# Input standardisation and the spreading of inverse sums: from VectorE to GpSimd

## Chip, cores and metric

One core of a Trainium2 chip (NeuronCore) runs the whole program in one launch. The metric is device time in microseconds, the median of the runs of a kernel. All times below are of the kernel before the change unless said otherwise.

## The reference, cut to what matters

The input x has 16 sequences of 512 rows with 256 features, float32. Four layers follow each other, each with a residual: a masked attention ("first attention"), a feed-forward layer with blockwise FP4 rounding, a second attention of another kind, and the same feed-forward layer again.

```python
def _layernorm(x, axis=-1, eps=1e-05):
    m = jnp.mean(x, axis=axis, keepdims=True)
    v = jnp.var(x, axis=axis, keepdims=True)
    return (x - m) / jnp.sqrt(v + eps)
...
    x = x + _L0_attn_a_ref(_layernorm(x, axis=-1), L0_attn_a_Wq, L0_attn_a_Wk, L0_attn_a_Wv, L0_attn_a_Wo)
```

Only this line is touched. The first attention has 16 heads of 16 features: scores from Q and K, a mask (one pattern for the first 8 heads, another for the last 8), a softmax over the keys, the product with V, and an output projection.

## The kernel before, in words

The first attention is the function `attention_a`. Each engine has its own instruction stream, which it runs strictly in order, and engines meet through counting semaphores (`wait_ge`, `then_inc`). `bodies` (L63) lays out one body per sequence: body 0 ("first"), bodies 1 to 14 ("middle"), body 15 ("last"), and a short tail. All sequences stay in SBUF (`xs`), loaded one by one by SyncE's queue (`load`, L222): in body s the queue issues the load of sequence s + 2.

A body has 16 slots (n = 0 to 15), a slot four heads (j = 0 to 3). The main chain of a head goes through three engines: TensorE computes scores into one of four PSUM banks (`score_head`, L500, rows L509 and L511); VectorE adds the mask and takes the row's extreme value (`mask_max`, L348, row L355); ScalarE takes the exponential and the row's sum (`exps`, L431, row L436). One slot later TensorE transposes the result (`turn_head`, L515, row L520) and VectorE or ScalarE copies it out of PSUM (`move_turned`, L359 on VectorE, row L364, and L440 on ScalarE, row L445); another slot later TensorE multiplies it with V (`weigh`, L523, row L535). A score bank is free for the next slot's head j only when `mask_max` has read it.

Between these run side jobs, one per slot, which share one PSUM bank (`side`) and so follow each other strictly. `a_side_jobs` (L47) says which slot has which: R1 in slot 0, V1 in 1, y0 and y1 in 2 and 3, xT0 and xT1 in 4 and 5, Q0, K0 in 6, 7, R0 in 8, V0, Q1, K1 later. TensorE does a side job at the end of its slot (`do_side`, L468); VectorE or ScalarE takes the result away one slot later.

- xT0, xT1 (row L476) transpose the standardised input `xh` of the next sequence; Q, K and V (rows L480, L484) are made from it. They wait for `s_xh`.
- y0, y1 (row L496) are the output projection of the sequence before; VectorE adds them to `xs` (L344).
- R0, R1 (row L489) transpose `rec`, the inverse softmax sums spread over 16 columns per head, for heads 0 to 7 and 8 to 15. ScalarE copies the result (L427) and VectorE scales the attention output with it (`move_out`, L373).

What the change concerns is work that VectorE does between these:

- `statistics` (L299): four `bn_stats` (L302), four `bn_aggr` (L306) and one add (L308) for sequence s + 1, at the end of slot 1 of body s.
- GpSimd raises the variances to the power -0.5 (`rstd_of`, L288, row L290). In this stage it does nothing else after the first 15 us, in which it clears buffers.
- `normalise` (L311): four `tensor_scalar` (L314) write `xh` of sequence s + 1, at the end of slot 2.
- `reciprocals` (L366): the reciprocal of the sums (L368), a wait for it, and the copy (L371) that spreads each of the 32 values over 16 columns of `rec`. It stands behind `mask_max` of head 1 in slot 8 for R0, and in slot 0 of the next body for R1.

Of the kernel before, what the change touches and what calls it, by code (L numbers as in the profile page):

```python
# [7 lines left out]
ALU = mybir.AluOpType  # L8
# [15 lines left out]
def wait(eng, sem, value):  # L24

    if not isinstance(value, int) or value > 0:
        eng.wait_ge(sem, value)
# [9 lines left out]
A_FAR = 16  # L37
A_REST = A_FAR + A_NEAR
A_NARROW = A_REST + P
A_WIDE = P + (TILES - 1) * A_NARROW  # L40
A_SIDE_FRONT = ["xT0", "xT1", "Q0", "K0", "V0", "Q1", "K1"]

# [29 lines left out]
def attention_a(nc, s_passed, xs, ident, consts, x_in, w_q, w_k, w_v, w_o, masks):  # L72
    front = len(A_SIDE_FRONT)
    ctx = ExitStack()
    with ctx:
        def sb(name, shape, dt=FP32):
            return ctx.enter_context(nc.sbuf_tensor("a_" + name, shape, dt))
# [4 lines left out]
        def sem(name):  # L82
            return ctx.enter_context(nc.semaphore("a_" + name))
# [5 lines left out]
        mask = sb("mask", [P, SEQ + P + (TILES - 1) * A_NARROW])  # L89
        stats = sb("stats", [P, TILES, 6])  # L90
        mv = sb("mv", [P, TILES, 2])
        vare = sb("vare", [P, TILES])
        rstd = sb("rstd", [P, TILES])
        xh = sb("xh", [P, TILES, H])
# [12 lines left out]
        inv_sums = sb("inv_sums", [P, TILES, 8])  # L107
        rec = sb("rec", [P, 2, TILES, P])
# [9 lines left out]
        s_x = sem("x_loaded")  # L118
        s_w = sem("weights_loaded")
        s_zero = sem("padding_zeroed")  # L120
        s_ln = sem("ln_statistics")
        s_var = sem("variance_ready")
        s_rstd = sem("rstd_ready")
        s_xh = sem("xh_ready")
        s_job = sem("side_ready")
        s_free = sem("side_free")
# [10 lines left out]
        s_inv = sem("inverse_sums_ready")  # L137
# [142 lines left out]
        @block.gpsimd  # L280
        def _(pool):
            pool.memset(vb[:], 0.0).then_inc(s_zero, 1)
            pool.memset(stack_q[:].bitcast(FP32), 0.0).then_inc(s_zero, 1)
            pool.memset(stack_k[:].bitcast(FP32), 0.0).then_inc(s_zero, 1)
            pool.memset(wide_k[:].bitcast(FP32), 0.0).then_inc(s_zero, 1)
            pool.memset(v_rest[:], 0.0).then_inc(s_zero, 1)

            def rstd_of(s):  # L288
                pool.wait_ge(s_var, s + 1)
                pool.tensor_tensor(out=rstd[:], in0=vare[:], in1=consts[:, 0:TILES],  # L290
                                   op=ALU.pow).then_inc(s_rstd, 1)

            rstd_of(0)
            for s in range(1, SEQS):
                rstd_of(s)

        @block.vector
        def _(dve):
            def statistics(s):  # L299
                wait(dve, s_x, (s + 1) * 16)  # L300
                for t in range(TILES):
                    dve.bn_stats(out=stats[:, t, :], in_=x_tile(xs, s, t)).then_inc(s_ln, 1)  # L302
                dve.wait_ge(s_ln, s * 9 + 4)
                dve.sem_inc(s_passed, 1)
                for t in range(TILES):
                    dve.bn_aggr(out=mv[:, t, :], in_=stats[:, t, :]).then_inc(s_ln, 1)  # L306
                dve.wait_ge(s_ln, s * 9 + 8)
                dve.tensor_scalar(out=vare[:], in0=mv[:, :, 1], scalar1=LN_EPS, scalar2=None,  # L308
                                  op0=ALU.add).then_inc(s_var, 1)

            def normalise(s):  # L311
                dve.wait_ge(s_rstd, s + 1)
                for t in range(TILES):
                    dve.tensor_scalar(out=xh[:, t, :], in0=x_tile(xs, s, t), scalar1=mv[:, t, 0:1],  # L314
                                      scalar2=rstd[:, t:t + 1], op0=ALU.subtract, op1=ALU.mult)\
                       .then_inc(s_xh, 1)
                dve.sem_inc(s_ln, 1)

            def move_side(s, order, job):
                k = job_index(s, order, job)  # L320
# [44 lines left out]

            def reciprocals(s, c):  # L366
                dve.wait_ge(s_prob, s * 64 + 32 * c + 32)
                dve.reciprocal(out=inv_sums[:], in_=sums[:, c, :, :]).then_inc(s_inv, 1)  # L368
                dve.wait_ge(s_inv, 2 * s + c + 1)
                src = inv_sums[:].rearrange("p t h -> p (t h)").unsqueeze(2).to_broadcast([P, 8 * TILES, 16])  # L370
                dve.tensor_copy(rec[:, c, :, :].rearrange("p t (h d) -> p (t h) d", d=16), src).then_inc(s_rec, 1)  # L371

            def move_out(s, c):  # L373
                dve.wait_ge(s_rsb, s * 2 + c + 1)
# [3 lines left out]
            def body(s, kind):  # L378
                jobs, order = a_side_jobs(kind)
                for n in slots(kind):  # L380
                    turned_group = behind(s, n, 1, kind)
                    for j in range(4):
                        if kind != "tail":
                            mask_max(s, n, j)
                        if j in (0, 2) and turned_group:
                            move_turned(*turned_group, j)
                        if j == 1 and n == 8:
                            reciprocals(s, 0)
                        if j == 1 and n == 0 and kind != "first":
                            reciprocals(s - 1, 1)  # L390
                        job = jobs.get(n - 1, "-")
                        if j != (2 if job[0] in "QKR" else 1):
                            continue
                        if job[0] == "R":
                            move_out(sequence(s, job), int(job[1]))
                        elif job[0] in "QKVy" or job == "xT1":
                            move_side(s, order, job)
                    if n == 1 and kind in ("first", "middle"):
                        statistics(s + 1)
                    if n == 2 and kind in ("first", "middle"):  # L400
                        normalise(s + 1)

            dve.wait_ge(s_w, 5 * 16)
            statistics(0)
            normalise(0)
            for job in ("xT1", "Q0", "K0", "V0", "Q1", "K1"):
                move_side(None, None, job)
            bodies(dve, body)
# [1784 lines left out]
```

## Time and profile before

| what | value |
|---|---|
| time, median of 3 runs | 3568.77 us (3567.9 to 3569.11) |
| span of the profiled execution, first to last instruction | 3544.7 us |
| TensorE busy over the span | 3052.4 us (86%) |
| VectorE busy | 2796.0 us (79%) |
| ScalarE busy | 2188.0 us (62%) |
| GpSimd busy | 1119.2 us (32%) |
| first attention, within the span | from 0 to about 1057 us |

The profiled execution gives its span and no device time of its own beside it; the median of the runs is 24.1 us longer than that span, which is time before the first and after the last instruction. The profile calls TensorE PE (its weight loads PEld), VectorE DVE, ScalarE ACT, GpSimd POOL and SyncE SP; a suffix q marks an engine's instruction queue. In a timeline a line has the start, the time that it covers, engine, source line, operation, output <- inputs and shape, how often it occurs in a row, and in square brackets the idle time of that engine just before it with what ended it. Matmul ends are modelled, so matmuls of different lines overlap a little in the rows.

### The profile page before, as it was taken

To read this page: it belongs to the slowest core of one execution; us is meant where nothing else is said; L and a number is where in the kernel's file an instruction comes from. 1 tells how busy PE (TensorE), PEld (TensorE's weight loads), DVE (VectorE), ACT (ScalarE), POOL (GpSimd) and SP (SyncE) were. 2 spreads that over 40 slices of the span, in tenths; PEclk is the share of its full clock that TensorE was granted. 3 is DMA by queue.
4 is the path that set the end of the run, shared out by engine and by line. 5 is a ranking of instruction groups with operands and counts; after the bars stand their busy time and mean duration, and the time that the engine had idled before them with its cause. 6 is when DMAs were issued, how large, how long until landed. Compare 5 with 4: busy or idle time off the path is not lost. (4 is left out here: it accounts for less than half of the span.)

```text
span 3544.7 us, 69866 instructions
## 1 busy us (share of the span) xinstructions
PE 3052.4 (86%) x23640; PEld 2351.6 (66%) x23640; DVE 2796.0 (79%) x7241; ACT 2188.0 (62%) x5392; POOL 1119.2 (32%) x665
## 2 busy tenths in 40 slices
PE   5898888988886999995888888888888886799998
PEld 3666666666655888884555556556555554788888
DVE  4777777767767999992788888888888886799997
ACT  3777777777762434441777878777777785344443
POOL 1000000000004555553124444433333343455554
PEclk9999999999996999997899989999999997899999
DMA  5354453534422000001344444344434443111000
GB/s 91 51 75 65 61 76 50 75 65 62 72 37 106 13 19 19 19 19 30 48 63 69 64 73 69 60 63 70 66 60 70 68 61 83 42 37 34 28 31 25
DMA packets 134180, 193.96 MB, mean 55 GB/s; under 512 B 15126, under 2 KB 81558, under 8 KB 133142
## 3 DMA queue, kind: packets, MB, share of 16 engines
q1 hardware_dynamic: 133830, 189.49, 31.3%
q8 instruction: 196, 3.21, 0.4%
q14 instruction: 154, 1.26, 0.2%
HBM read 45.65 MB, written 28.84 MB: 21 GB/s over the span
## 5 line engine op out<-in xcount | busy, mean ns | idle before, releaser
L436 ACT ACTIVATE a_probs<-a_probs,a_negmax 128x176 f32<-128x176 f32 (+4 forms) x1024 | 502.4, 491 | 261.0 <-DVE a_negmax L355 257.2
L355 DVE CUSTOM_DVE_ANT_0 a_probs<-a_mask,a_score 128x176 f32<-128x176 f32 (+4 forms) x1024 | 403.6, 399 | 254.5 <-PE a_score L511 116.6
L520 PE MATMUL a_turned<-ident,a_probs 128*128 128x128 f32 (+1 forms) x2176 | 405.2, 280 | 60.3 <-DVE a_pT L364 32.8
L1752 DVE CUSTOM_DVE_ANT_0 b_u<-b_u,b_score 128x512 f32<-128x512 f32 x512 | 340.3, 680 | 129.7 <-PE b_score L2007 128.3
L1877 ACT ACTIVATE b_u<-b_u,b_negmax 128x512 f32<-128x512 f32 x512 | 367.1, 717 | 107.0 <-DVE b_negmax L1752 105.4
L1281 PE MATMUL f_y_bank<-f_wdT,f_hqT 128*128 128x256 f32 x1536 | 357.0, 382 | 40.7 <-ACT f_hqT L1220 37.7
L1744 DVE SCALAR_TENSOR_TENSOR b_u<-b_u,b_score 128x1024 f32<-128x1024 f32 x256 | 309.6, 1214 | 92.1 <-ACT b_u L1870 89.6
L1870 ACT ACTIVATE b_u<-b_score 128x1024 f32<-128x1024 f32 x256 | 262.2, 1025 | 159.8 <-PE b_score L1997 159.3
L1281 PEld LDWEIGHTS f_y_bank<-f_wdT,f_hqT 128*128 128x128 f32 x1536 | 284.6, 190 | 89.6 <-issue 56.5
L2016 PE MATMUL b_turned<-ident,b_u 128*128 128x128 f32 x2048 | 318.1, 280 | 24.1 <-DVE b_pT L1758 18.9
L520 PEld LDWEIGHTS a_turned<-ident,a_probs 128*128 128x128 f32 (+1 forms) x2176 | 237.3, 134 | 136.1 <-ACT a_probs L436 61.5
L1213 ACT ACTIVATE f_h_mag<-f_hu 128x704 f32<-128x704 f32 x128 | 100.9, 789 | 341.8 <-POOL f_hu L1096 341.8
L2016 PEld LDWEIGHTS b_turned<-ident,b_u 128*128 128x128 f32 x2048 | 247.0, 144 | 95.6 <-issue 61.8
L1104 POOL TENSOR_TENSOR f_hq<-f_h_mark,f_nscale 128x704 f32<-128x704 f32 x128 | 177.7, 1388 | 404.4 <-DVE f_h_mark L1162 399.6
L290 POOL TENSOR_TENSOR a_rstd<-a_vare,consts 128x4 f32<-128x4 f32 x16 | 16.1, 1008 | 907.1 <-DVE a_vare L308 907.1
L2007 PE MATMUL b_score<-b_stack 96*128 96x512 f32 x512 | 270.9, 544 | 19.8 <-DVE b_u L1744 19.7
L1264 PE MATMUL f_gate<-f_wguT,f_xqT 128*128 128x352 f32 x1536 | 284.7, 335 | 0.0
L1264 PE MATMUL f_up<-f_wguT,f_xqT 128*128 128x352 f32 x1536 | 277.6, 330 | 0.0
L1264 PEld LDWEIGHTS f_gate<-f_wguT,f_xqT 128*128 128x128 f32 x1536 | 250.4, 193 | 0.1
L1264 PEld LDWEIGHTS f_up<-f_wguT,f_xqT 128*128 128x128 f32 x1536 | 244.8, 189 | 0.0
L364 DVE COPY a_pT<-a_turned 128x256 f32<-128x256 f32 (+3 forms) x512 | 223.5, 437 | 3.4 <-PE a_turned L520 1.2
L1997 PE MATMUL b_score<-b_units 96*128 96x512 f16 x512 | 159.1, 393 | 63.0 <-DVE b_u L1744 50.3
(237 smaller groups left out, 7037.0 us busy)
## 6 DMA issues: line engine op xcount, KB each, us to landing
b_stack<-b_part SPq DMA_DIRECT2D x192, 256.0 KB, 8.1
a_stack_q<-a_part SPq DMA_DIRECT2D x192, 128.0 KB, 4.5
a_wide_k<-a_part SPq DMA_DIRECT2D x96, 164.0 KB, 7.8
a_stack_k<-a_part SPq DMA_DIRECT2D x96, 128.0 KB, 4.6
xs<-in_x_dram SPq DMA_DIRECT2D x16, 512.0 KB, 10.6
x_before_b<-xs SPq DMA_DIRECT2D x16, 512.0 KB, 2.9
b_xin<-x_before_b SPq DMA_DIRECT2D x16, 512.0 KB, 12.3
b_xres<-x_before_b SPq DMA_DIRECT2D x16, 512.0 KB, 3.8
```

Of the source, the lines that this page charges most:

```text
L355: dve.tensor_tensor_reduce(out=probs[:, n % 2, j, 0:keys(n)], in0=mask_of(n), in1=score[j][:, 0:keys(n)], scale=-1.0, scalar=3.0e38, op0=A ...
L364: dve.tensor_copy(pT[:, n % 2, j, 0:t, :], turned[0][:, 0:t, :]).then_inc(s_mv_v, 1)
L436: act.activation(probs[:, n % 2, j, 0:keys(n)], probs[:, n % 2, j, 0:keys(n)], ACT.Exp, bias=negmax[:, n, j:j + 1], scale=-1.0, accum_out= ...
L520: m = nc.tensor.transpose(turned[j % 2][0:rows, u, :], chunk(n, probs[:, n % 2, j, :], u), ident[:])
L1264: m = mm(dst[:, a, 0:HALF], xqT[:, i, k, t * P:(t + 1) * P], wguT[:, j, k, at:at + HALF], start=p == 0, stop=p == len(products) - 1)
L1281: m = mm(y_bank[:, 0:H], hqT[:, t % 2, c * P:(c + 1) * P], wdT[:, c, :], start=c == 0, stop=c == IC - 1)
L1744: dve.scalar_tensor_tensor(out=u[:, g, d, :], in0=u[:, g, d, :], scalar=10.0, in1=score[:, d, :], op0=ALU.add, op1=ALU.mult).then_inc(s_u, 1)
L1752: dve.tensor_tensor_reduce(out=u[:, n, j, :], in0=u[:, n, j, :], in1=score[:, j, :], scale=-0.05, scalar=3.0e38, op0=ALU.add, op1=ALU.min, ...
L1870: act.activation(u[:, g, d, :], score[:, d, :], ACT.Sin, scale=PI_IN).then_inc(s_sin, 1)
L1877: act.activation(u[:, n, j, :], u[:, n, j, :], ACT.Exp, bias=negmax[:, n, j:j + 1], scale=-1.0, accum_out=sums[:, c, t, j:j + 1]).then_inc ...
L2007: mm(score[:, j, :], stack[0:96, 0, c, j, t * P:(t + 1) * P], stack[0:96, 1, c, j, :], start=True, stop=True).then_inc(s_score, 1)
L2016: m = nc.tensor.transpose(turned[j % 2][:, t, :], u[:, n, j, t * P:(t + 1) * P], ident[:])
```

## The change

GpSimd standardises the input of sequences 1 to 15, and does the spreading copy; VectorE keeps sequence 0 (`standard_first`) and the reciprocals.

```diff
-            def rstd_of(s):
-                pool.wait_ge(s_var, s + 1)
-                pool.tensor_tensor(out=rstd[:], in0=vare[:], in1=consts[:, 0:TILES],
-                                   op=ALU.pow).then_inc(s_rstd, 1)
...
+            def summed(src, out, done):
+
+                width = H // 2
+                while width:
+                    to = out.unsqueeze(2) if width == 1 else square[:, :, 0:width]
+                    pool.tensor_tensor(out=to, in0=src[:, :, 0:width], in1=src[:, :, width:2 * width],
+                                       op=ALU.add).then_inc(s_ln, 1)
+                    done += 1
+                    pool.wait_ge(s_ln, done)
+                    src, width = square, width // 2
+                return done
+
+            def standard(s):
+
+                pool.wait_ge(s_x, 16 * (s + 1))
+                before = None if s == 1 else s - 2
+                pool.wait_ge(s_free, job_index(before, a_side_jobs("first" if s == 2 else "middle")[1], "xT1") + 1)
+                done = summed(xs[:, s, :, :], nmean[:], LN_STEPS * (s - 1))
+                pool.tensor_scalar(out=nmean[:], in0=nmean[:], scalar1=-1.0 / H, scalar2=None, op0=ALU.mult).then_inc(s_ln, 1)
+                pool.wait_ge(s_ln, done + 1)
+                for t in range(TILES):
+                    m = pool.tensor_scalar(out=xh[:, t, :], in0=x_tile(xs, s, t), scalar1=nmean[:, t:t + 1], scalar2=None,
+                                           op0=ALU.add)
+                m.then_inc(s_ln, 1)
+                pool.wait_ge(s_ln, done + 2)
+                pool.tensor_tensor(out=square[:], in0=xh[:], in1=xh[:], op=ALU.mult).then_inc(s_ln, 1)
+                pool.wait_ge(s_ln, done + 3)
+                done = summed(square, vare[:], done + 3)
+                pool.tensor_scalar(out=vare[:], in0=vare[:], scalar1=1.0 / H, scalar2=LN_EPS, op0=ALU.mult,
+                                   op1=ALU.add).then_inc(s_ln, 1)
+                pool.wait_ge(s_ln, done + 1)
+                pool.tensor_tensor(out=rstd[:], in0=vare[:], in1=consts[:, 0:TILES], op=ALU.pow).then_inc(s_ln, 1)
+                pool.wait_ge(s_ln, done + 2)
+                for t in range(TILES):
+                    pool.tensor_scalar(out=xh[:, t, :], in0=xh[:, t, :], scalar1=rstd[:, t:t + 1], scalar2=None,
+                                       op0=ALU.mult).then_inc(s_xh, 1)
+
+            def spread_sums(s, c):
+
+                if s > 0:
+                    at = s - 1 + c
+                    kind = {0: "first", SEQS - 1: "last"}.get(at, "middle")
+                    pool.wait_ge(s_free, job_index(at, a_side_jobs(kind)[1], f"R{c}") + 1)
+                pool.wait_ge(s_inv, 2 * s + c + 1)
+                src = inv_sums[:].rearrange("p t h -> p (t h)").unsqueeze(2).to_broadcast([P, 8 * TILES, 16])
+                pool.tensor_copy(rec[:, c, :, :].rearrange("p t (h d) -> p (t h) d", d=16), src).then_inc(s_rec, 1)
+
+            pool.wait_ge(s_first, 2 * TILES + 1)
+            pool.tensor_tensor(out=rstd[:], in0=vare[:], in1=consts[:, 0:TILES], op=ALU.pow).then_inc(s_rstd, 1)
+            standard(1)
+            for s in range(SEQS):
+                spread_sums(s, 0)
+                if s + 2 < SEQS:
+                    standard(s + 2)
+                spread_sums(s, 1)
...
             def reciprocals(s, c):
                 dve.wait_ge(s_prob, s * 64 + 32 * c + 32)
+                wait(dve, s_rec, 2 * s + c)
                 dve.reciprocal(out=inv_sums[:], in_=sums[:, c, :, :]).then_inc(s_inv, 1)
-                dve.wait_ge(s_inv, 2 * s + c + 1)
-                src = inv_sums[:].rearrange("p t h -> p (t h)").unsqueeze(2).to_broadcast([P, 8 * TILES, 16])
-                dve.tensor_copy(rec[:, c, :, :].rearrange("p t (h d) -> p (t h) d", d=16), src).then_inc(s_rec, 1)
...
-                    if n == 1 and kind in ("first", "middle"):
-                        statistics(s + 1)
-                    if n == 2 and kind in ("first", "middle"):
-                        normalise(s + 1)
```

`summed` adds halves of the 256 features onto each other, eight times, until one value per row is left.

## Rows read from the trace of the kernel before

**Rows 1.** Stretch, length, busy us (count) of PE PEld DVE ACT POOL, clock, DMA.

```profile
929.00:992.00 63.00, 56.77 (x555) 41.18 (x553) 46.26 (x196) 46.53 (x172) 1.01 (x1) 1.00 0.39 58
```

**Rows 2.** Timeline of VectorE, body 14, slots 1 to 3.

```profile
935.20 1.40 DVE L302 BATCH_NORM_STATS2 a_stats<-xs 128x6 f32<-128x256 f32 x4
...
937.69 0.28 DVE L364 COPY a_pT<-a_turned 128x128 f32<-128x128 f32 x1
...
939.78 1.38 DVE L314 TENSOR_SCALAR a_xh<-xs,a_mv,a_rstd 128x256 f32<-128x256 f32 x4
941.37 0.42 DVE L355 CUSTOM_DVE_ANT_0 a_probs<-a_mask,a_score 128x256 f32<-128x256 f32 x1 [0.21 <-PE a_turned L520]
```

**Rows 3.** Timeline of TensorE, body 14, slots 1 to 3.

```profile
934.39 2.05 PE L484 MATMUL a_side<-a_wv,a_xT 128*128 128x128 f32 x16 [0.30 <-ACTq L429]
...
938.13 0.30 PE L520 MATMUL a_turned<-ident,a_probs 128*128 128x128 f32 x1 [0.55 <-DVE a_pT L364]
...
939.04 1.99 PE L496 MATMUL a_side<-a_wo,a_oT 128*128 128x256 f32 x8
940.68 0.47 PE L511 MATMUL a_score<-a_stack_k,a_stack_q 112*128 112x256 f32 x1
```

**Rows 4.** Timelines of TensorE and VectorE, body 15, slots 1 to 3.

```profile
997.35 2.05 PE L484 MATMUL a_side<-a_wv,a_xT 128*128 128x128 f32 x16 [0.30 <-ACTq L429]
...
1001.43 1.99 PE L496 MATMUL a_side<-a_wo,a_oT 128*128 128x256 f32 x8
1003.08 0.47 PE L511 MATMUL a_score<-a_stack_k,a_stack_q 112*128 112x256 f32 x1
...
1004.12 0.42 DVE L355 CUSTOM_DVE_ANT_0 a_probs<-a_mask,a_score 128x256 f32<-128x256 f32 x1 [1.86 <-PE a_turned L520]
```

**Rows 5.** Timeline of VectorE, one mask instruction, in body 7 and in body 14.

```profile
544.68 0.34 DVE L355 CUSTOM_DVE_ANT_0 a_probs<-a_mask,a_score 128x176 f32<-128x176 f32 x1 [1.98 <-PE a_turned L520]
...
986.71 0.34 DVE L355 CUSTOM_DVE_ANT_0 a_probs<-a_mask,a_score 128x176 f32<-128x176 f32 x1 [1.64 <-PE a_turned L520]
```

**Rows 6.** Timelines of VectorE and TensorE, body 0, slots 2 and 3.

```profile
57.78 1.38 DVE L314 TENSOR_SCALAR a_xh<-xs,a_mv,a_rstd 128x256 f32<-128x256 f32 x4
...
59.99 0.41 PE L520 MATMUL a_turned<-ident,a_probs 128*128 128x128 f32 x2 [0.64 <-DVE a_pT L364]
```

**Rows 7.** Timelines of VectorE and TensorE's weight loads around R0 and R1.

```profile
523.12 0.35 DVE L368 RECIPROCAL a_inv_sums<-a_sums 128x32 f32<-128x32 f32 x1
...
525.91 0.42 PEld L489 LDWEIGHTS a_side<-ident,a_rec 128*128 128x128 f32 x4 [1.10 <-DVE a_part L328]
...
551.20 0.35 DVE L368 RECIPROCAL a_inv_sums<-a_sums 128x32 f32<-128x32 f32 x1
551.58 0.43 DVE L371 COPY a_rec<-a_inv_sums 128x512 f32<-128x512 f32 x1
...
552.39 0.47 PEld L489 LDWEIGHTS a_side<-ident,a_rec 128*128 128x128 f32 x4
```

**Rows 8.** Groups of GpSimd, whole span: shape, count, busy us, mean ns, idle before.

```profile
L915 POOL TENSOR_TENSOR f_xu<-f_xh,f_x_inv 128x1024 f32<-128x1024 f32 x32 | 63.0, 1969 | 9.7 <-DVE f_x_inv L950 9.7
...
L290 POOL TENSOR_TENSOR a_rstd<-a_vare,consts 128x4 f32<-128x4 f32 x16 | 16.1, 1008 | 907.1 <-DVE a_vare L308 907.1
L1568 POOL TENSOR_TENSOR b_shift<-b_nmean,b_rstd 128x4 f32<-128x4 f32 x48 | 9.7, 201 | 3.8
...
L286 POOL MEMSET a_v_rest<- 128x768 f32 x1 | 0.8, 759 | 0.0
...
L2068 POOL TENSOR_SCALAR_AFFINE_SELECT ident<-ident 128x128 f32<-128x128 f32 x1 | 0.3, 293 | 0.2 <-POOL consts L2066 0.2
```

**Rows 9.** SyncE's queue in body 7, and that load in the page's DMA issues.

```profile
503.87 0.60 SPq L224 DMA_DIRECT2D xs<-in_x_dram  x1
...
xs<-in_x_dram SPq DMA_DIRECT2D x16, 512.0 KB, 10.6
```

**Rows 10.** Source line L1752, second attention: duration ns min/median/max, first and last start.

```profile
L1752 DVE CUSTOM_DVE_ANT_0 b_u<-b_u,b_score x512: 668/679/690, 1720.4 to 2959.6; 128x512 f32<-128x512 f32 x171
```

More of the change, by code:

```diff
@@ L39 @@
 A_NARROW = A_REST + P
+LN_STEPS = 21
 A_WIDE = P + (TILES - 1) * A_NARROW
@@ L91, in attention_a @@
         mv = sb("mv", [P, TILES, 2])
+        nmean = sb("nmean", [P, TILES])
+        square = sb("square", [P, TILES, H])
         vare = sb("vare", [P, TILES])
@@ L120, in attention_a @@
         s_zero = sem("padding_zeroed")
-        s_ln = sem("ln_statistics")
-        s_var = sem("variance_ready")
-        s_rstd = sem("rstd_ready")
+        s_ln = sem("norm_steps")
+        s_first = sem("first_statistics")
+        s_rstd = sem("first_rstd_ready")
         s_xh = sem("xh_ready")
@@ L286, in _ @@
             pool.memset(v_rest[:], 0.0).then_inc(s_zero, 1)
-            def rstd_of(s):
-                pool.wait_ge(s_var, s + 1)
-                pool.tensor_tensor(out=rstd[:], in0=vare[:], in1=consts[:, 0:TILES],
-                                   op=ALU.pow).then_inc(s_rstd, 1)
-            rstd_of(0)
-            for s in range(1, SEQS):
-                rstd_of(s)
+            def summed(src, out, done):
[8 more added lines that the diff above has]
+                return done
@@ L297, in _, with standard_first @@
+            pool.wait_ge(s_first, 2 * TILES + 1)
[6 more added lines that the diff above has]
+                spread_sums(s, 1)
         @block.vector
         def _(dve):
-            def statistics(s):
-                wait(dve, s_x, (s + 1) * 16)
+            def standard_first():
+                dve.wait_ge(s_x, 16)
@@ L301, in statistics @@
                 for t in range(TILES):
-                    dve.bn_stats(out=stats[:, t, :], in_=x_tile(xs, s, t)).then_inc(s_ln, 1)
-                dve.wait_ge(s_ln, s * 9 + 4)
+                    dve.bn_stats(out=stats[:, t, :], in_=x_tile(xs, 0, t)).then_inc(s_first, 1)
+                dve.wait_ge(s_first, TILES)
                 dve.sem_inc(s_passed, 1)
                 for t in range(TILES):
-                    dve.bn_aggr(out=mv[:, t, :], in_=stats[:, t, :]).then_inc(s_ln, 1)
-                dve.wait_ge(s_ln, s * 9 + 8)
+                    dve.bn_aggr(out=mv[:, t, :], in_=stats[:, t, :]).then_inc(s_first, 1)
@@ L308, in statistics @@
+                dve.wait_ge(s_first, 2 * TILES)
                 dve.tensor_scalar(out=vare[:], in0=mv[:, :, 1], scalar1=LN_EPS, scalar2=None,
-                                  op0=ALU.add).then_inc(s_var, 1)
-            def normalise(s):
-                dve.wait_ge(s_rstd, s + 1)
+                                  op0=ALU.add).then_inc(s_first, 1)
+                dve.wait_ge(s_rstd, 1)
                 for t in range(TILES):
[L314 to L317, printed above, removed]
+                    dve.tensor_scalar(out=xh[:, t, :], in0=x_tile(xs, 0, t), scalar1=mv[:, t, 0:1],
+                                      scalar2=rstd[:, t:t + 1], op0=ALU.subtract, op1=ALU.mult).then_inc(s_xh, 1)
@@ L397, in body @@
                             move_side(s, order, job)
-                    if n == 1 and kind in ("first", "middle"):
-                        statistics(s + 1)
-                    if n == 2 and kind in ("first", "middle"):
-                        normalise(s + 1)
             dve.wait_ge(s_w, 5 * 16)
-            statistics(0)
-            normalise(0)
+            standard_first()
             for job in ("xT1", "Q0", "K0", "V0", "Q1", "K1"):
```

## The prediction

> **What bounds the kernel now.** I read the busy time of one body first. Body 14 takes 63 us, of which TensorE is busy 56.8, VectorE 46.3, ScalarE 46.5 and GpSimd 1.0, at the full clock (granted 1.00, 2.4 GHz) [rows 1]. So in this stage TensorE's queue sets the pace, with about 6 us of idle time per body. Freeing VectorE pays only where a VectorE instruction makes TensorE idle. The question is therefore not what the moved work costs on VectorE but how much TensorE idle time it causes, and that is read from the timelines of both engines around slots 1 to 3.
>
> The statistics start at 935.20 and take 1.40 us for the four `bn_stats` alone; the next copy of a transposed tile starts only at 937.69 [rows 2]. TensorE, in order, stands 0.55 us for that copy [rows 3]. From the start of V1 to the start of y0 it takes 939.04 - 934.39 = 4.65 us [rows 3].
>
> The standardisation (1.38 us) starts at 939.78 [rows 2], while TensorE does y0 from 939.04 to 940.68 [rows 3]. The mask of slot 3 comes after it at 941.37, and what it waited for last was TensorE, for 0.21 us [rows 2]. So y0 hides the whole of it.
>
> Body 15 is a control that the kernel brings along: it has the same side jobs in slots 0 to 3, but neither statistics nor standardisation, as there is no sequence 16. There V1 to y0 takes 1001.43 - 997.35 = 4.08 us, 0.57 less; y0 to the first score of slot 3 takes 1003.08 - 1001.43 = 1.65 us against 1.64 in body 14 [rows 3, 4]. So the statistics cost a body 0.57 us and the standardisation nothing.
>
> **The change part by part.**
>
> *Statistics and standardisation off VectorE, bodies 1 to 14:* 14 x 0.57 = 8.0 us gained, all from the statistics. What is late next there is TensorE itself: y0 follows as soon as the last copies are done.
>
> *Body 0:* it has no y0 to cover the standardisation, which runs from 57.78 to about 59.17; TensorE then stands 0.64 us for a copy behind it [rows 6]. The gain lies between that 0.64 and the whole 1.38; I take the middle, 1.0 us. The front (sequence 0) keeps its work on VectorE and its power on GpSimd: nothing.
>
> *The spreading copy off VectorE:* 0.43 us per half body [rows 7]. I cost it at nothing on VectorE: the mask behind it waits for a score of TensorE anyway, in both halves. If TensorE were earlier there, up to 0.4 us a half would show.
>
> *The spreading copy on GpSimd.* For R1 the reciprocal ends at 551.20 + 0.35 = 551.55 and TensorE takes up `rec` at 552.39 without idle time [rows 7]. That is 0.84 us for hand-over, copy, hand-over. TensorE starts 0.16 us after the end (937.97) of the copy that it waited for [rows 2, 3], some of it a weight load; I allow 0.1 for each hand-over, which leaves 0.64 us for the copy. GpSimd shows no copy in this trace. From below: a pure write of 768 elements takes 0.76, so 512 take 0.51. From above: a two-input product of 1024 takes 1.97 and a tiny one 0.20, so 512 two-input elements take 0.20 + 512 x 1.73 ns = 1.09. Nearest is the one-input select of 128 elements at 0.293: with a fixed part of 0.2 that gives 0.57 for 512, with 0.1 it gives 0.87 [rows 8]. I take the middle, 0.7, which makes TensorE late by 0.06 in each of 15 bodies: 0.9 us lost. The bounds are 0 and 0.45 a body (6.8 us). TensorE's late start passes down the chain to V1, so it counts in full.
>
> For R0 nothing is lost: TensorE stands 1.10 us there for K0's low part, until 525.91, 2.4 us after the reciprocal's end at 523.47 [rows 7]. In the tail R1 stands alone on the path; the longer copy costs about 0.3 there.
>
> By the Trainium skill (GPSIMD Engine Reference, "Engine selection" and "Performance versus the Vector engine"), one-input elementwise work on GpSimd runs at roughly line rate, some 1.03 cycles an element at 1.2 GHz when bound by its port. As an estimate from that page 512 elements are 0.44 us before any fixed cost, the copy would fit, and the sum would be 0.9 us better than mine; no row here shows a one-input copy.
>
> *GpSimd's own time.* `standard` issues 16 adds, one square, three tiny instructions with the power, and eight `tensor_scalar` of 256. One tree of adds is 8 x 0.20 + 1020 elements x 1.73 ns = 3.4 us, two 6.7; the square 2.0; the eight at most 8 x (0.20 + 256 x 1.73 ns) = 5.1; two tiny ones 0.4; the power 1.0 [rows 8]; 21 waits on itself, allowed 0.1 each, 2.1: 17.3 us. It starts behind the spread for R0 (about 524.2) and must be done when the reciprocal for R1 ends (551.55) [rows 7]: 27.4 us, 1.6 times what I count. So I cost it at nothing; the cover is this half body. `xh` itself is wanted only four slots later still, at xT0.
>
> *Waits added.* GpSimd waits for x of sequence s + 2: the load is issued at 503.87 and lands 10.6 us later, 9 us ahead of need [rows 9]. VectorE waits before each reciprocal for the spread of half a body earlier: all masks stand behind that wait, but the spread is long done, unless `standard` overruns. SyncE's queue and its order do not change. The other waits of GpSimd (xT1, R) are for jobs done a body or slots ahead.
>
> *VectorE beside a busy GpSimd.* The mask instruction with one operand in SBUF and one in PSUM takes 668 to 690 ns over all 512 in the second attention, where GpSimd runs long additions all along [rows 10]; every VectorE instruction left in the bodies but the reciprocal has one operand in PSUM. Nothing.
>
> **Sum:** 8.0 + 1.0 - 0.9 - 0.3 = 7.8 us. The profiled span is 24.1 us shorter than the median of the runs; that part lies outside and I leave it. 3568.8 - 7.8 = **3561.0 us**.
>
> **The rivals.**
>
> *A. The gain is given back in slot 3.* In body 15 the mask of slot 3 comes 1.04 us after the start of its score, in body 14 0.69 [rows 2 to 4]: 0.35 of the 0.57 is lost again. Against it: the same kind of extra 0.35 turns up at other places, as in body 7, where one mask stands 1.98 us against 1.64 in body 14 [rows 5], so I read it as a chance delay. If it belongs to the place, a body gains 0.22: 14 x 0.22 + 1.0 - 0.9 - 0.3 = 2.9, so 3565.9 us.
>
> *B. The copy is dear.* At 1.09 us R1 is late by 0.45: 8.0 + 1.0 - 6.8 - 0.7 = 1.5 gained, 3567.3 us. For it: nothing shows a cheap copy on GpSimd. Against: two-input rows are all that give this much.
>
> *C. GpSimd overruns (slower).* `standard` stands ahead of the spread for R1 in GpSimd's queue. Each us beyond 27.4 is a us of TensorE idle in 14 bodies; it decides from about 28 us. If every instruction costs twice my count, 34.6 us, the loss is 14 x 7.2 = 101 less 9 gained: about 3661 us. For it: no `tensor_scalar` of this kind is in the trace on GpSimd. Against: the 1.6-fold room.
>
> That the change does not do what it says I leave out: the diff takes every named instruction out of the bodies.
>
> **How the numbers follow.** A measurement of this kernel can tell about 0.2% (7.1 us) from no change. Forecast as told 0.56, A 0.18, B 0.18, C 0.08. Within the forecast's case a copy of over 0.75 us, or a body 0 at its lower bound, brings the gain under 7.1: 0.46 of it is faster, 0.10 same. A and B are same, with 0.01 of luck above. So faster 0.47, same 0.44, slower 0.09 (C and some drift). The forecast's own range is 3559 (copy hidden, body 0 in full, 9.4) to 3564; the range reaches over A and B: 3558 to 3568.
>
> **What would show it.** Right: V1 to y0 at about 4.1 us in bodies 1 to 14; no TensorE idle for the copy there; GpSimd's `standard` at 15 to 20 us, ended well before the R1 reciprocal; GpSimd's copy near 0.7 us and TensorE idle under 0.1 us before R1; bodies of about 62.4 us. Wrong: idle time of TensorE before R1 of several tenths (B), the mask of slot 3 later by 0.35 in every body (A), `standard` over 27 us (C), or VectorE's own rows longer where GpSimd is busy.

## The result, and the profile after

The kernel after takes 3547.34 us (median of 4 runs, 3544.64 to 3552.54); the kernel before 3568.94 us (4 runs, 3567.90 to 3569.12, of which three are those of the table ahead of the prediction). The ratio is 0.9951 with the interval 0.9936 to 0.9965: 21.6 us faster, where 7.8 was forecast and 10.8 was the most that the range allowed. The direction was right; the time lies below the range.

The page of the kernel after, its span and its busy times:

```profile
span 3550.8 us, 70121 instructions
...
PE 3070.4 (86%) x23640; PEld 2368.4 (67%) x23640; DVE 2740.0 (77%) x7014; ACT 2185.7 (62%) x5392; POOL 1392.0 (39%) x1102
```

Here the first surprise stands: the span of this faster kernel is 6.1 us *longer* than the 3544.7 us of the profile of before. The execution that it shows took 3552.54 us, 1.7 us more than its span. So it was before's profile, and not only the change, that had to be understood; the experiments begin there.

The places that the prediction named do what it said. The windows of bodies 13 and 14 of the kernel after (columns as in [rows 1], then DMA's share and GB/s):

```profile
857.86:920.25 62.39, 56.73 (x554) 41.19 (x553) 42.21 (x180) 46.55 (x171) 19.12 (x30) 1.00 0.46 67
920.25:982.90 62.65, 56.75 (x554) 41.18 (x553) 42.29 (x180) 46.42 (x171) 1.22 (x2) 1.00 0.38 58
```

The first score of body 15, in the kernel before and in the kernel after:

```profile
991.94 0.31 PE L511 MATMUL a_score<-a_stack_k,a_stack_q 112*128 112x128 f32 x1
```

```profile
982.91 0.31 PE L551 MATMUL a_score<-a_stack_k,a_stack_q 112*128 112x128 f32 x1
```

From the first score of body 1 to that of body 15 the kernel before takes 991.94 - 107.80 = 884.14 us, the kernel after 982.91 - 107.20 = 875.71: 0.60 us less per body, as the mean of 14. VectorE is 4 us less busy in a body, GpSimd 18 us more (body 14 has no further sequence to standardise). TensorE, body 14, slots 1 to 3 (answers to [rows 3]):

```profile
925.66 2.05 PE L524 MATMUL a_side<-a_wv,a_xT 128*128 128x128 f32 x16 [0.30 <-ACTq L469]
...
929.42 0.30 PE L560 MATMUL a_turned<-ident,a_probs 128*128 128x128 f32 x1 [0.17 <-ACT a_pT L485]
929.74 2.00 PE L536 MATMUL a_side<-a_wo,a_oT 128*128 128x256 f32 x8
931.38 0.47 PE L551 MATMUL a_score<-a_stack_k,a_stack_q 112*128 112x256 f32 x1
```

From V1 to y0 it is now 929.74 - 925.66 = 4.08 us, the value that body 15 showed before [rows 4], and the stand of 0.55 us for VectorE's copy is gone; the 0.17 us is for a copy of ScalarE, as it was before. VectorE there (answers to [rows 2]):

```profile
929.94 0.28 DVE L411 COPY a_pT<-a_turned 128x128 f32<-128x128 f32 x1
...
932.07 0.42 DVE L402 CUSTOM_DVE_ANT_0 a_probs<-a_mask,a_score 128x256 f32<-128x256 f32 x1 [1.51 <-PE a_turned L560]
```

The mask of slot 3 comes 932.07 - 931.38 = 0.69 us after the start of its score, as in body 14 before: nothing is given back there (rival A). Slot 3 takes 4.15 to 4.20 us in every middle body, as before.

GpSimd from the spread for R0 of sequence 7 to the spread for R1:

```profile
519.11 0.61 POOL L336 COPY a_rec<-a_inv_sums 128x512 f32<-128x512 f32 x1 [34.07 <-DVE a_inv_sums L416]
519.69 1.27 POOL L296 TENSOR_TENSOR a_square<-xs 128x512 f32<-128x512 f32 x1
...
524.30 3.63 POOL L312 TENSOR_SCALAR a_xh<-xs,a_nmean 128x256 f32<-128x256 f32 x4
528.01 1.90 POOL L316 TENSOR_TENSOR a_square<-a_xh 128x1024 f32<-128x1024 f32 x1
...
535.69 3.63 POOL L325 TENSOR_SCALAR a_xh<-a_xh,a_rstd 128x256 f32<-128x256 f32 x4
546.83 0.61 POOL L336 COPY a_rec<-a_inv_sums 128x512 f32<-128x512 f32 x1 [7.51 <-DVE a_inv_sums L416]
```

The standardisation runs from 519.69 to 539.32, 19.6 us where 17.3 was estimated; then GpSimd stands 7.51 us before it may spread again. Rival C is refuted with that room. Around R1 (answers to [rows 7]), VectorE and TensorE's weight loads:

```profile
546.35 0.35 DVE L416 RECIPROCAL a_inv_sums<-a_sums 128x32 f32<-128x32 f32 x1
547.49 0.29 DVE L402 CUSTOM_DVE_ANT_0 a_probs<-a_mask,a_score 128x128 f32<-128x128 f32 x1 [0.79 <-PE a_score L551]
...
547.55 0.46 PEld L529 LDWEIGHTS a_side<-ident,a_rec 128*128 128x128 f32 x4
```

The reciprocal ends at 546.70, GpSimd starts 0.13 later and ends at 547.44, TensorE loads the result 0.11 later without a bracket, so without idle time. No matmul of R1 in the bodies has idle time before it in this trace. The copy took 0.61 us, not 0.7, and the hand-over came in time: rival B is refuted, and the 0.9 us that was set down for it is nothing. VectorE's freed time shows up as 0.79 us of waiting for TensorE, as forecast: nothing. Nor do VectorE's own instructions get longer beside the busy GpSimd: the 360 masks of 128x176 before body 15 take 332 ns on average, 331 in the kernel before.

### The profile page after: what moved, and what is told of

Its sections match the earlier page's. It is cut to its first block and busy times, and to the rows that moved or that the text cites. A ratio compares the mean times of both kernels' runs of the same rounds, so it can differ in the third digit from the quotient of the medians.

```text
span 3550.8 us, 70121 instructions
## 1 busy us (share of the span) xinstructions
PE 3070.4 (86%) x23640; PEld 2368.4 (67%) x23640; DVE 2740.0 (77%) x7014; ACT 2185.7 (62%) x5392; POOL 1392.0 (39%) x1102
## 5 line engine op out<-in xcount | busy, mean ns | idle before, releaser
L1784 DVE SCALAR_TENSOR_TENSOR b_u<-b_u,b_score 128x1024 f32<-128x1024 f32 x256 | 310.2, 1215 | 94.1 <-ACT b_u L1910 91.8
L1910 ACT ACTIVATE b_u<-b_score 128x1024 f32<-128x1024 f32 x256 | 262.1, 1024 | 164.8 <-PE b_score L2037 164.6
L336 POOL COPY a_rec<-a_inv_sums 128x512 f32<-128x512 f32 x32 | 19.5, 611 | 703.4 <-DVE a_inv_sums L416 703.4
L1606 POOL TENSOR_TENSOR b_rstd<-b_vare,consts 128x4 f32<-128x4 f32 x48 | 48.7, 1015 | 471.0 <-DVE b_vare L1693 470.9
```

The costliest lines, as they stand in the source:

```text
L1784: dve.scalar_tensor_tensor(out=u[:, g, d, :], in0=u[:, g, d, :], scalar=10.0, in1=score[:, d, :], op0=ALU.add, op1=ALU.mult).then_inc(s_u, 1)
L1910: act.activation(u[:, g, d, :], score[:, d, :], ACT.Sin, scale=PI_IN).then_inc(s_sin, 1)
```

## The experiments

### The kernel before against itself, and the change again

`b0` is the kernel before, unedited, run like an experiment; `a0` is the kernel after.

> The kernel before, unchanged, run against itself to see its own spread. Theory 1 (the first attention gained about 9 us, as its bodies show, and the other 12 us of the measured 21.6 are a stretch outside it that runs differently from execution to execution): the times of this kernel are not one value; its executions reach from about 3546 (the span of the first profile, 3544.7, plus about 1.8) to about 3569, and two profiles of it differ after the first attention, not in it. Theory 2 (the change itself takes 22 us out of the timed executions, 24 us of which lie outside the span before): all times at 3568 to 3569 and a new profile again has a span of 3545 with 24 us outside.

> The changed kernel, unchanged. Theory 1: spread of about 3540 to 3560, overlapping that of the kernel before; first attention ends 9 to 10 us earlier than before in its profile, bodies of 62.4 us. Theory 2: 3545 to 3553, never within 10 us of the kernel before.

`b0`: 3559.51 us (11 runs, 3554.18 to 3562.09), ratio 1.0007 (0.9997 to 1.0016). `a0`: 3546.53 us (3539.70 to 3549.59) against 3555.05 of before (30 runs, 3544.85 to 3562.15), ratio 0.9974 (0.9963 to 0.9986). So here the change is worth 8.5 us between the medians, and one and the same program takes anything within some 17 us.

What differs between two executions of the kernel before is seen in the windows. First those of the profile of before, then those of `b0`: the first attention up to the first score of body 15, and the second attention from the last matmul of the feed-forward layer before it to its own last.

```profile
0.00:991.90 991.90, 863.10 (x8259) 622.02 (x8260) 699.92 (x2921) 699.35 (x2535) 30.21 (x28) 0.99 0.43 67
1635.20:3007.10 1371.90, 1131.33 (x9024) 769.12 (x9024) 1082.80 (x2438) 1019.69 (x2003) 515.24 (x241) 0.91 0.42 65
```

```profile
0.00:991.90 991.90, 863.52 (x8259) 622.49 (x8260) 700.10 (x2921) 699.39 (x2535) 30.23 (x28) 0.99 0.43 67
1637.00:3023.90 1386.90, 1154.26 (x9025) 784.69 (x9024) 1084.48 (x2438) 1018.87 (x2003) 515.28 (x241) 0.89 0.41 65
```

The first attention is the same to 0.1 us. The second differs by 15.0 us: with the same matmuls TensorE is busy 1154 us instead of 1131, at a granted clock of 0.89 instead of 0.91. Adding up the stretches granted 1.2 GHz, it stood at that level for 250.8 us in the one and 309.5 us in the other. The two feed-forward layers differ by 3 us at most. The kernel after has the same scatter: 1385.4 us (291.9 at half clock) in its first profile, 1378.0 (257.8) in `a0`. The change touches no instruction of that stage.

And the time outside the span: in each run that lists both, time less span is 1.7 to 2.1 us. The span of 3544.7 us therefore belongs, by this difference, to an execution of about 3546.5 us, 22 us faster than the median beside it.

### Which part of the change pays

`ln_only` leaves the spreading copy on VectorE; `rec_only` moves only that copy.

```diff
 # ln_only against the kernel after
-                spread_sums(s, 0)
+                pool.wait_ge(s_rec, 2 * s + 1)
...
-                spread_sums(s, 1)
...
-                wait(dve, s_rec, 2 * s + c)
...
+                dve.tensor_copy(rec[:, c, :, :].rearrange("p t (h d) -> p (t h) d", d=16), src).then_inc(s_rec, 1)
```

```diff
 # rec_only against the kernel before
+                spread_sums(s, 0)
+                spread_sums(s, 1)
...
+                wait(dve, s_rec, 2 * s + c)
...
-                dve.tensor_copy(rec[:, c, :, :].rearrange("p t (h d) -> p (t h) d", d=16), src).then_inc(s_rec, 1)
```

> Standardisation on GpSimd, spreading copy back on VectorE. The terms of the prediction: statistics 0.57 us a body, standardisation 0 but 1.0 in body 0, spreading copy 0 on VectorE and a loss of at most 0.06 a body on GpSimd. So the first attention ends as in the changed kernel, within 1 us: body 15's first score near 983 us, V1 to y0 at 4.08 us, bodies of 62.4. Rival (the copy off VectorE carries part of the gain): bodies longer than 62.6.

> Only the spreading copy on GpSimd, statistics and standardisation left on VectorE. By the terms of the prediction: no gain; bodies of 63.0 as before, body 15's first score at 992 or up to 1 us later, V1 to y0 at 4.65. Rival (the copy off VectorE carries part of the gain): bodies under 62.9.

`ln_only`: 3545.89 us, ratio 0.9972 (0.9961 to 0.9983), first score of body 15 at 983.6. `rec_only`: 3553.14 us, ratio 0.9993 (0.9983 to 1.0003), first score at 991.5 against 991.9. The standardisation carries the gain; the copy is worth no more than 0.4 to 0.7 us by the traces, and by the times not to be told from nothing.

### The two halves of the standardisation, put back one by one

`again_stats` is the kernel after with the statistics done once more on VectorE in slot 1, `again_norm` with the four `tensor_scalar` once more in slot 2; what they write is read by nobody. These two, `pool_6` and `shift40` ran once each, so only their traces are compared; their times (3551.72 and 3546.69 us here, against 3555.57 for the kernel before beside them) lie within the scatter of 17 us.

```diff
+if n == 1 and kind in ("first", "middle"):            # again_stats
+    for t in range(TILES):
+        m = dve.bn_stats(out=stats[:, t, :], in_=x_tile(xs, 0, t))
...
+if n == 2 and kind in ("first", "middle"):            # again_norm
+    for t in range(TILES):
+        m = dve.tensor_scalar(out=spare_x[:, t, :], in0=x_tile(xs, 0, t), scalar1=mv[:, t, 0:1],
+                              scalar2=mv[:, t, 1:2], op0=ALU.subtract, op1=ALU.mult)
```

> The changed kernel with bn_stats, bn_aggr and the add put back on VectorE at their old place (on sequence 0's rows; the result is used by nobody). Theory (the statistics are what TensorE waited for): V1 to y0 back from 4.08 to 4.65 us in bodies 1 to 14, bodies back from 62.4 to 63.0, body 15's first score about 8 us later than in the changed kernel, near 991. Rival (the gain is a general lightening of VectorE, of which the statistics are 2.2 of 4.6 us a body): about half of that, near 987.

> The changed kernel with four tensor_scalar of 128x256 put back on VectorE at the old place of the standardisation (into a tile that nobody reads). Theory (y0 covers them): bodies 1 to 14 stay at 62.4, only body 0, which has no y0, is longer, by 0.6 to 1.4 us; body 15's first score at 983.5 to 984.3. Rival (general lightening of VectorE): bodies about 0.2 longer, body 15's first score near 986.

`again_stats`, VectorE and then TensorE in body 14:

```profile
932.12 1.40 DVE L447 BATCH_NORM_STATS2 a_stats<-xs 128x6 f32<-128x256 f32 x4
...
934.15 0.42 DVE L404 CUSTOM_DVE_ANT_0 a_probs<-a_mask,a_score 128x256 f32<-128x256 f32 x1
934.50 0.08 DVE L404 DVE_READ_ACCUMULATOR2_ANT a_negmax<- 128x1 f32 x1
934.50 0.29 DVE L413 COPY a_pT<-a_turned 128x128 f32<-128x128 f32 x1
```

```profile
931.31 2.05 PE L537 MATMUL a_side<-a_wv,a_xT 128*128 128x128 f32 x16 [0.30 <-ACTq L482]
...
934.94 0.30 PE L573 MATMUL a_turned<-ident,a_probs 128*128 128x128 f32 x1 [0.44 <-DVE a_pT L413]
...
935.85 1.99 PE L549 MATMUL a_side<-a_wo,a_oT 128*128 128x256 f32 x8
```

The stand for the copy is back: 0.44 us, and V1 to y0 takes 4.54. Body 15 starts at 988.8, 5.9 us later than in the kernel after. That is less than the 8 us expected and lies between it and the rival's 4. The block put back is shorter than the old one: the copy behind it starts 934.50 - 931.31 = 3.19 us after V1, not 3.30 as in [rows 2, 3], presumably because it announces its steps 3 times, not 9. 14 x 0.46 = 6.4 us is near the 5.9. What speaks against the rival, a general lightening of VectorE, is the stand itself, which is back at its old place, and `again_norm`.

`again_norm`, VectorE in body 14:

```profile
931.75 1.38 DVE L447 TENSOR_SCALAR a_spare_x<-xs,a_mv 128x256 f32<-128x256 f32 x4
933.34 0.42 DVE L404 CUSTOM_DVE_ANT_0 a_probs<-a_mask,a_score 128x256 f32<-128x256 f32 x1 [0.22 <-PE a_turned L567]
```

The same picture as in [rows 2]: after 1.38 us of work VectorE still waits 0.22 us for TensorE. The fastest middle bodies stay at 62.4 us; body 15 starts at 984.1, 1.2 us later than after, of which body 0, which has no y0, takes 0.8 (62.44 us instead of 61.66). So the statistics were the whole price in the bodies, and the standardisation cost only body 0. Slot 3 of body 0, in which TensorE stands behind it, shows this best: 3.93 to 4.16 us in the six traces of this case with that work on VectorE there, 2.90 to 3.10 in the eight without.

### What an overrun of GpSimd would cost

`pool_6` gives GpSimd six more squares of 1024 elements at the end of `standard`.

```diff
+if s > 1:
+    for i in range(6):
+        pool.tensor_tensor(out=square[:], in0=xs[:, s, :, :], in1=xs[:, s, :, :], op=ALU.mult).then_inc(s_more, 1)
+        pool.wait_ge(s_more, 6 * (s - 2) + i + 1)
```

> The changed kernel with six more squares of 128x1024 at the end of GpSimd's standard() for sequences 2 to 15, each waited for (about 1.97 us each, 11.8 in all). In the changed kernel GpSimd idles 7.5 us between the end of standard() and the spread for R1. Theory (the spread stands behind it in the queue; beyond the room every us is a us of TensorE): R1 is late by 11.8 - 7.4 = 4.4 us in bodies 1 to 14, in all 55 to 62 us longer. Rival (idle time that TensorE has later in the body takes most of it up): under 30 us longer.

3623.55 us, and body 15 starts at 1064.0, 81.1 us later than in the kernel after; more than expected. GpSimd, TensorE and the windows of slots 0, 1 and 2 of body 8:

```profile
584.03 7.81 POOL L330 TENSOR_TENSOR a_square<-xs 128x1024 f32<-128x1024 f32 x4
591.90 0.61 POOL L342 COPY a_rec<-a_inv_sums 128x512 f32<-128x512 f32 x1
```

```profile
592.66 1.09 PE L535 MATMUL a_side<-ident,a_rec 128*128 128x128 f32 x4 [4.08 <-POOL a_rec L342]
```

```profile
585.84:593.40 7.56, 3.24 (x35) 2.42 (x33) 2.29 (x14) 3.42 (x17) 6.37 (x5) 0.87 0.00 0
593.40:598.91 5.51, 5.51 (x43) 4.87 (x41) 2.00 (x11) 2.67 (x11) 0.00 (x0) 0.56 0.00 0
598.91:602.83 3.92, 3.73 (x28) 2.68 (x26) 2.51 (x12) 2.51 (x10) 0.00 (x0) 1.00 0.18 53
```

The stand itself is as rival C has it: 6 x 1.95 = 11.7 us of work less the 7.51 us of room is 4.2, and TensorE stands 4.08. But slot 0 grew from 2.93 to 7.56 us and slot 1 from 4.28 to 5.51: the granted clock is 0.87 in slot 0, 0.56 in slot 1 and full again in slot 2. Each of the 14 bodies has one such stretch of 6.8 us at 1.2 GHz, the level below the full 2.4, which begins during the stand; the kernel after has none there. In body 8 that makes 5.86 us, and 14 x 5.86 = 82. An overrun of 4.2 us costs here 1.4 times its own length; other lengths were not run.

### The extra 0.35 us

`shift40` is the kernel before with 40 semaphore increments ahead of VectorE's work, so that every later instruction has a number higher by 40.

```diff
+for _ in range(40):
+    dve.sem_inc(s_passed, 1)
```

> The kernel before with 40 semaphore increments ahead of VectorE's first instruction, some us of nothing at the start of the launch while it waits for the weights. Two profiles of the kernel before show mask instructions that start 0.35 us late at the same program places (body 15 slot 3, body 3 slot 2, body 7 slot 14), and the places lie a multiple of 128 VectorE instructions apart. Theory (every 128th instruction of VectorE's stream starts 0.35 us late, and it shows where VectorE is waiting): all of these move to other instructions, 40 places earlier in the program; body 15's slot 3 is then 4.15 us on TensorE instead of 4.51. Rival (the delay belongs to body 15's slot 3, where the gain would be given back): it stays at 4.5.

The mask of slot 3 of body 15, in `b0` and in `shift40`:

```profile
1004.10 0.42 DVE L355 CUSTOM_DVE_ANT_0 a_probs<-a_mask,a_score 128x256 f32<-128x256 f32 x1 [1.86 <-PE a_turned L520]
```

```profile
1003.50 0.42 DVE L355 CUSTOM_DVE_ANT_0 a_probs<-a_mask,a_score 128x256 f32<-128x256 f32 x1 [1.51 <-PE a_turned L522]
```

The extra 0.35 us left this place and turned up at others; the run took 3558.39 us. Counted from 0 over all of VectorE's instructions in the trace, semaphore instructions included, the masks that start late behind a wait are numbers 447, 959, 1983, 2367, 2623, 3903, 4031, 4543 and 4671 in the profile of before and in `b0` alike; 831, 1215, 1471, 2751, 2879 and 4415 in `shift40`; 575, 1087, 3135 and 3519 in the kernel after. Each is 63 more than a multiple of 128. (One more mask is late in each of the two programs of VectorE's old order, 3776 and 2624: it stands right behind such a number.) Masks with such a number that wait for nothing, as 2495, are not late. So the delay belongs to the instruction's number, not to slot 3; it shows where VectorE waits for its input anyway and is hidden elsewhere. That it hangs on the number is shown; what happens there is not.

### A version that beats both, and two more pairs

`early_low` is the kernel after with K0's low part moved up behind the reciprocal in slot 8, and Q0's ahead of a copy in slot 7; `a1` is the kernel after beside it.

```diff
                     for j in range(4):
+                        job = jobs.get(n - 1, "-")
...
+                        if job == "Q0" and j == 2:
+                            move_side(s, order, job)
...
-                        job = jobs.get(n - 1, "-")
-                        if j != (2 if job[0] in "QKR" else 1):
+                        if job == "K0" and j == 1:
+                            move_side(s, order, job)
+                        if job in ("Q0", "K0") or j != (2 if job[0] in "QKR" else 1):
```

> The kernel after with two moves in VectorE's order: the low part of K0 goes one place up in slot 8, right behind the reciprocal (head 1 instead of head 2), and the low part of Q0 ahead of the copy of the transposed tile in slot 7. In the kernel after TensorE stands 1.10 us before R0 for the low part of K0 (body 7, weight load at 521.42) and about 1.05 us before K0 for the low part of Q0, in each body. Theory: TensorE alone sets the pace here, so what it stands less counts in full: about 0.8 us a body at R0 (a mask of 0.35 and a copy of 0.29 no longer stand ahead) and about 0.27 at K0, 1.0 us a body, 15 us in all; the first score of body 15 near 968 instead of 982.9, bodies of 61.4 us, ratio to the kernel before about 0.993. Rival: the mask and the copy that now come later make TensorE stand as long a little further on (the first scores of slot 9 wait for a bank), and the first attention stays within 3 us of the kernel after.

> The kernel after once more, on the chip of the run beside it, so that the two can be compared. First score of body 15 at 982.8 to 982.9 as in its two executions so far, bodies of 62.4 us; the span anywhere from 3538 to 3552 with the half-clock time of the second attention; ratio to the kernel before 0.9963 to 0.9986 again.

`early_low`: 3533.86 us (3530.15 to 3538.68), ratio 0.9944 (0.9932 to 0.9957); `a1`: 3543.61 us, ratio 0.9972 (0.9956 to 0.9988), its first score of body 15 at 983.4, 0.5 later than expected. TensorE's weight loads for K0 and R0 in body 7, first of the kernel after, then of `early_low`:

```profile
515.30 0.30 PEld L520 LDWEIGHTS a_side<-a_xT,a_wk 128*128 128x128 f32 x2 [1.29 <-DVE a_part L375]
...
521.42 0.42 PEld L529 LDWEIGHTS a_side<-ident,a_rec 128*128 128x128 f32 x4 [1.10 <-DVE a_part L375]
```

```profile
509.46 0.30 PEld L524 LDWEIGHTS a_side<-a_xT,a_wk 128*128 128x128 f32 x2 [1.11 <-DVE a_part L375]
...
514.83 0.42 PEld L533 LDWEIGHTS a_side<-ident,a_rec 128*128 128x128 f32 x4 [0.35 <-DVE a_part L375]
```

R0 gains 0.75 us and K0 0.18; slot 9 gives 0.17 back (4.28 to 4.45), a small part of what the rival had. Body 15 starts at 971.0 instead of 982.9: 0.8 us a body, below the 1.0 expected, since K0's move brought less than 0.27 and slot 9 gave some back. It is the same lesson as the change itself: what counts is which VectorE instruction TensorE stands for, not how much VectorE does.

`b1` and `a2` are the two kernels once more.

> The kernel before once more. My theory: its time is the same work at a granted clock that differs from one execution to the next, nearly all of it in the second attention; so the profiled execution, whatever its time, has its first score of body 15 at 991.9 and the first attention's end at 1055 to 1056, and its second attention takes 1372 us plus about a quarter of each us that it stands at half clock beyond 250.8. If it comes out at 3568, that stage stands near 335 us at half clock. Rival: a slow execution of the kernel before has something in the first attention that the change takes away, and body 15 starts later than 992.

> The kernel after beside it. Theory: 9 to 10 us from the first attention and nothing else, a ratio of 0.9972 to 0.9974 as on the two chips so far, whatever the level of the kernel before on this chip. Rival: on a chip where the kernel before runs at 3568 the change gives back about 21 us (ratio 0.994), so that it does something to the later stages there.

`a2`: 3543.61 us against 3555.89, ratio 0.9971 (0.9959 to 0.9983), the third time the same ratio; before reached 3568.00 in those runs, and the rival's ratio of 0.994 did not come. `b1`: 3554.13 us (11 runs, 3543.75 to 3563.91), ratio 0.9992 (0.9976 to 1.0008). The profile of `b1` came out at 3552.46 us and not at 3568: body 15 at 993.1 (body 0 took 63.3 us, 1 us more than before; the 14 bodies behind it 884.0, as ever), the second attention 1376.5 us with 260.9 at half clock, where the line through the first two points gives 1374.5. Over all 14 traces of this case the length of the second attention, from its own first matmul on, goes with its time at half clock (correlation 0.93), with single executions up to 2.6 us off a line. In the trace of `a2` body 15 starts at 984.8: body 14 took 64.3 us there, with a granted clock of 0.77 from 968 to 975, so the first attention is not free of this either. An execution of the kernel before near 3568 was never seen in a trace.

## Why the prediction was wrong

**The failing step** is one sentence of the sum: "The profiled span is 24.1 us shorter than the median of the runs; that part lies outside and I leave it." The note under the table of times says the same. It does not lie outside. About 1.8 us do, also at that level: the three later runs of the kernel before that reached it, 3567.56, 3568.00 and 3568.82 us, list spans of 3565.8, 3566.2 and 3567.0. At that level the other 22 us are thus inside the span, the difference between a short execution and runs at the long end of the scatter. Those three runs list a mean granted clock of 0.937, the profile of before 0.948. With the two levels, full and half, that is some 449 us at half clock against 369, and by the two second attentions above (15.0 us for 58.7 more at half clock) 80 us more make some 20 of the 22; this is an estimate from the listed clocks.

I took a gain measured inside one execution off a median that belonged to others, and gave the range no term for how far two sets of runs can stand apart. In 80 later runs, on two chips, the kernel before took 3543.75 to 3568.82 us, median 3555.05, and only 3 of them reached 3567; all four runs beside the result did. The kernel after took 3539.70 to 3551.23 in 21 runs, median 3545.23. The level of 3568 is the rare one; 3547 is near what the kernel after shows everywhere. So the mechanism of the forecast held and its starting point did not; that the time came out 12 us beyond the change's own gain is, as far as the runs show, luck of the runs it was compared with.

**The change's own gain** is 0.26 to 0.29% by the three later ratios, 9 to 10 us, and the traces put it in the first attention. The last matmul of that stage, in `b0` and in the kernel after:

```profile
1053.44 1.99 PE L496 MATMUL a_side<-a_wo,a_oT 128*128 128x256 f32 x8 [0.85 <-DVE xs L344]
```

```profile
1043.78 2.00 PE L536 MATMUL a_side<-a_wo,a_oT 128*128 128x256 f32 x8 [0.85 <-DVE xs L391]
```

| term | forecast us | measured us | from |
|---|---|---|---|
| statistics, bodies 1 to 14 | +8.0 | +8.0 | slot 2 4.49 to 3.92, late starts apart |
| body 0 | +1.0 | +0.4 to 1.2 | before and `b0` 62.04, 62.25; after and `a0` 61.66, 61.10 |
| copy before R1 | -0.9 | 0 | 0.61 us, no TensorE idle |
| tail | -0.3 | 0 | reciprocal to product 2.59, then 2.60 |
| late starts in bodies 1 to 14 | not set down | +0.4 | the rest, 8.43 less 8.0 |
| late starts in body 15, slots 3 and 11 | not set down | +0.6 | 0.35 and 0.28 |
| sum | 7.8 | 9.4 to 10.2 | last matmul 9.7 earlier |

The other traces put that matmul at 1054.2 us (the profile of before) and 1054.6 (`b1`), and at 1043.7, 1044.3 and 1045.7 (`a0`, `a1`, `a2`): 9.7 us between the means of three and four, with 1 to 2 us of scatter. In the profile of before, slot 11 of body 15 took 3.62 us instead of 2.57, and the granted clock fell to half inside it; the 0.28 of that slot is therefore read from `b0`.

So the reading of the bound, the use of body 15 as a control and the term for the statistics held to a hundredth of a us a body. The 1.0 for body 0 is borne out by its slot 3, 3.94 to 3.07; the rest of that body scatters by as much (63.3 us in `b1`). The two terms for the copy erred by 1.2 us on the careful side, and some 1.0 came from late starts that the new instruction count happens to hide. With 9.7 us off, my sum would still have given 3559. One remark on the chances was wrong: with body 0 at its lower bound the gain would be 7.4 us, not under 7.1.

**The rivals.** A is refuted, and for the reason given, though "a chance delay" is the wrong word: in the traces it is the same in every execution of a program and moves with the instruction count. B is refuted by the copy's 0.61 us, near the 0.57 that the nearest row gave and far from the two-input bound of 1.09. C is refuted by 7.5 us of room, but its price was too low: 14 x 7.2 = 101 counts the stand alone, and `pool_6` shows the clock's part on top.

**GpSimd's own sum** was 17.3 us against 19.6. The groups of GpSimd over the first attention of the kernel after (columns as in [rows 8]) show where:

```profile
L312 POOL TENSOR_SCALAR a_xh<-xs,a_nmean 128x256 f32<-128x256 f32 x60 | 54.5, 927 | 1.4
L325 POOL TENSOR_SCALAR a_xh<-a_xh,a_rstd 128x256 f32<-128x256 f32 x60 | 54.5, 925 | 1.5
...
L296 POOL TENSOR_TENSOR a_square<-a_square 128x256 f32<-128x256 f32 x30 | 21.8, 728 | 2.4
L296 POOL TENSOR_TENSOR a_square<-a_square 128x512 f32<-128x512 f32 x15 | 19.1, 1272 | 1.2
```

The eight `tensor_scalar` take 7.4 us; "at most 5.1", with the two-input price as the upper bound, was no bound. The sixteen adds take 7.3 us where 6.7 was set down, and the 21 waits 1.6 instead of 2.1. The Trainium skill (GPSIMD Engine Reference, "Performance versus the Vector engine") has elementwise work that is bound by its port at 1.03 cycles an element, and a two-input addition at some 2.6. For the spreading copy the trace is compatible with the first: 0.61 us against an estimate from that page of 0.44 before any fixed cost, and the copy fitted. An addition or a product with one value per partition does not go by it, if it counts as one input: 927 ns for 256 elements is more than the 728 ns of the two-input add of that size, and the measurement decides.

**What stays open.** Why the four runs of before beside the result all stood within 1.2 us of each other at a level that 3 of 80 later runs reached, and why the second attention's granted clock differs between executions of one program, was not settled: those four list neither span nor clock, and no trace of either kernel caught an execution above 3562.09 us. What is shown is that the length of that stage goes with its time at half clock, in both kernels, and that later runs at the level have the time in their span, at a lower clock. That the 12 us of the result beyond the change's own 9 to 10 are of this kind is inferred from that and from the three equal ratios, not traced.

## What to carry to other kernels

Set a profile's span against the time of that same execution, not against a median of others; where a kernel's runs spread more than the change is worth, the forecast needs a term for that, and the range as well. When an engine that is not the bound is relieved, count only the stands of the bounding engine that end with the moved instruction, and look for a body or stage that lacks the work: it is a control that costs no run. Work moved to an idle engine was free here as long as the queue behind it was not late; late by 4.2 us, it cost the wait and some 40% on top in clock.

## What the runs showed of the hardware

- In these programs masks of VectorE whose number, counted from 0, is 63 more than a multiple of 128 start up to 0.35 us late when VectorE is waiting; 40 more instructions ahead move the places.
- One program's second attention took 1371.9 to 1386.9 us in two executions, at a granted clock of 0.91 and 0.89, with the first attention and both feed-forward layers equal within 3 us.
- After a stand of TensorE of 4.1 us the granted clock was 0.56 over the next slot, which took 5.51 us instead of 4.28; each of 14 stands of 3.9 to 4.1 us brought a stretch of 6.8 us at 1.2 GHz.
- GpSimd takes 0.93 us for 128x256 elements with one value per partition as the second operand, 0.73 for a sum of two tiles of that size, and 0.61 to spread 32 values over 512.
